# First middle layer: the zeros of the source sums written in small parts, one part a turn

### What does this kernel compute?

```python
def _gat_layer(h, src, dst, Ws, Wd, a_s, a_d, bias):
    xs = (h @ Ws).reshape(N, H, C)          # N = 6250, H = 4, C = 32
    xd = (h @ Wd).reshape(N, H, C)
    alpha_s = jnp.sum(xs * a_s, axis=-1)
    alpha_d = jnp.sum(xd * a_d, axis=-1)
    e = jax.nn.leaky_relu(alpha_s[src] + alpha_d[dst], 0.2)
    emax = jax.ops.segment_max(e, dst, num_segments=N)
    ex = jnp.exp(e - emax[dst])
    denom = jax.ops.segment_sum(ex, dst, num_segments=N)
    alpha = ex / (denom[dst] + EPS)
    out = jax.ops.segment_sum(xs[src] * alpha[:, :, None], dst, num_segments=N)
    return out.reshape(N, H * C) + bias
...
deg = jax.ops.segment_sum(jnp.ones_like(hs, dtype=feats_n.dtype), hs, num_segments=n)
scaled = (deg ** -0.5)[:, None] * feats_n
agg = jax.ops.segment_sum(scaled[ts], hs, num_segments=n)
...
x = _layernorm(x + _L0_gnn_ref(...)); x = _layernorm(x + _L1_gnn_ref(...))
x = _layernorm(x + _L2_gnn_ref(...)); x = _layernorm(x + _L3_gnn_ref(...))
```

### Which lines change?

The zeros of each array are no longer written by one transfer of 50 tiles. In front SyncE writes the last two tiles of each array (48 and 49), and at the end of each of the first 24 turns the two tiles `2i` and `2i + 1` of each. That makes 100 transfers in place of four, with the same bytes. SyncE's loop becomes two loops, over turns 0 to 23 and over those that are left, as the other engines have them. The wait for all zeros stays at the end of the layer and counts all 100.

```diff
--- before.py
+++ after.py
@@ -1673,6 +1673,14 @@
                         def fetch_records(i, b):
                             sp.dma_start(fl[b][:, :, :], slots_of(i, b)).then_inc(fl_in[b], 16)
 
+                        TPT = NTP // HTURNS
+                        assert HTURNS * TPT + TPT == NTP
+
+                        def zero_tiles(j):
+                            for s in range(S):
+                                sp.dma_start(sum_d[s][ds(j * P, TPT * P), :].rearrange("(r p) c -> p r c", p=P),
+                                             bc(zeros, 1, TPT)).then_inc(zeroed, 16)
+
                         for b in range(NB):
                             fetch_rows(0, b)
                             fetch_records(0, b)
@@ -1680,9 +1688,7 @@
                             sp.dma_start(ids, src).then_inc(ids_in, 16)
                             sp.dma_start(w1[:, :, :], w1a).then_inc(w1_in, 16)
                             sp.wait_ge(blank_ok, 1)
-                            for s in range(S):
-                                sp.dma_start(sum_d[s].rearrange("(r p) c -> p r c", p=P),
-                                             bc(zeros, 1, NTP)).then_inc(zeroed, 16)
+                            zero_tiles(HTURNS * TPT)
 
                         if preparing:
                             for to, frm in ((w3[:, :, :], w1cT), (w4[:, :, :], w2a), (bb[:, :], b1b), (b3[:, :, :], b1c),
@@ -1692,8 +1698,7 @@
                             sp.wait_ge(rows4_ok, 1)
                             sp.dma_start(deg_d, degT[:, :, :]).then_inc(deg_out, 16)
 
-                        n = turns_of_batches(sp)
-                        with sp.Fori(0, n) as i:
+                        def turn(i, early):
                             for b in range(NB):
                                 sp.wait_ge(gathered[b], (i + 1) * 16 * SLOTS)
                                 sp.sem_inc(gate_s, 1)
@@ -1701,13 +1706,18 @@
                                 sp.wait_ge(places_read, i * NB + b + 1)
                                 sp.sem_inc(gate_s, 1)
                                 fetch_records(i + 1, b)
+                            if counting and early:
+                                zero_tiles(i * TPT)
+
+                        n = turns_of_batches(sp)
+                        both_loops(sp, n, turn)
                         for b in range(NB):
                             sp.wait_ge(rows_at[b], n * 16 + 16)
                             sp.sem_inc(gate_s, 1)
                             sp.wait_ge(fl_in[b], n * 16 + 16)
                             sp.sem_inc(gate_s, 1)
                         if counting:
-                            sp.wait_ge(zeroed, 16 * S)
+                            sp.wait_ge(zeroed, 16 * S * (HTURNS + 1))
                         if preparing:
                             sp.wait_ge(deg_out, 16)
 
```

### Where does the old version spend its time?

How to read it: one execution, slowest core, us unless ns; L and a number is a source line. 1 busy time by engine, 2 the same in 40 slices (tenths; PEclk the granted TensorE clock), 3 DMA queues, 4 the chain that set the end, 5 groups by cost and what they waited for, 6 DMA issues and landing times. The chain is left out here.

```text
span 8156.8 us, 81423 instructions
## 1 busy us (share of the span) xinstructions
PE 4222.6 (52%) x14438; PEld 2666.4 (33%) x14438; DVE 4880.2 (60%) x10888; ACT 1809.6 (22%) x3758; POOL 5749.7 (70%) x5435
## 2 busy tenths in 40 slices
PE   6278888733333433333333334777777755544442
PEld 5233333323332322222222222333334333333331
DVE  7289898766666545555455555665656555544443
ACT  0423333222222312222222223121112111110002
POOL 1577777637777567777577774777777578888886
PEclk8699999956555655555655557999999877755555
DMA  1543434543333334343333333555555534344444
GB/s 49 170 74 74 73 74 73 61 127 108 102 108 108 87 99 110 109 112 108 98 110 110 109 110 101 168 169 167 169 168 167 127 34 36 36 36 36 36 36 96
DMA packets 673822, 804.66 MB, mean 99 GB/s; under 512 B 312241, under 2 KB 513273, under 8 KB 672600
## 3 DMA queue, kind: packets, MB, share of 16 engines
q0 software_dynamic: 317520, 531.92, 32.3%
q1 hardware_dynamic: 313896, 114.11, 5.5%
q10 hardware_dynamic: 42336, 157.90, 5.4%
HBM read 578.06 MB, written 225.40 MB: 99 GB/s over the span
## 5 line engine op out<-in xcount | busy, mean ns | idle before, releaser
L1726 POOL DMA_INDIRECT big<-table_layer,slot_rows_L x2400 | 2297.3, 957 | 907.7 <-issue 766.0
L2486 POOL DMA_INDIRECT sums_by_source<-big,to x800 | 1265.3, 1582 | 279.8 <-issue 208.3
L1745 PE MATMUL own_ps_L<-of_tile_L,big 50*128 50x16 f32 x1224 | 283.2, 369 | 2074.7 <-DVE fade_L L1881 2064.6
L991 POOL DMA_INDIRECT big<-table_layer,idx_L x912 | 896.8, 983 | 330.1 <-issue 295.1
L2054 POOL DMA_INDIRECT big<-table_layer,rec_m x904 | 869.3, 962 | 275.5 <-issue 269.7
L1745 PEld LDWEIGHTS own_ps_L<-of_tile_L,big 50*128 50x128 f32 x1224 | 271.2, 324 | 2148.2 <-issue 2139.6
L2085 PE MATMUL ps<-big,w 128*128 128x512 f32 x1792 | 864.2, 628 | 0.0
L1083 PE MATMUL sums_L<-h,ident 128*128 128x512 f32 x1344 | 641.1, 622 | 299.8 <-DVE h L1167 299.8
L1902 DVE TENSOR_TENSOR_SCAN big<-h,products_L 128x1122 f32<-128x1122 f32 x300 | 747.4, 2491 | 10.3
L1862 DVE TENSOR_TENSOR z_L<-own_ps_L,big 128x64 f32<-128x64 f32 x150 | 39.1, 261 | 1168.3 <-DMA big<-table_layer,slot_rows_L 1168.3
L2294 PE MATMUL psM<-h,big 128*128 x1600 | 378.6, 411 | 625.3 <-issue 625.3
(11 more groups left out here) (445 smaller groups left out, 7266.0 us busy)
## 6 DMA issues: line engine op xcount, KB each, us to landing
hidden_edge_parts<-big ACTq DMA_DIRECT2D x72, 768.0 KB
hidden_edge_parts<-big ACTq DMA_DIRECT2D x72, 640.0 KB
big<-table_layer,slot_rows_L POOLq DMA_INDIRECT x2400
h<-in_edges ACTq DMA_DIRECT2D x75, 384.0 KB
h<-in_edges ACTq DMA_DIRECT2D x75, 320.0 KB
table_layer<-xr SPq DMA_DIRECT2D x49, 298.0 KB
big<-table_layer,idx_L POOLq DMA_INDIRECT x912
big<-table_layer,rec_m POOLq DMA_INDIRECT x904
```

The source lines that it names most:

```text
L991: G.indirect_dma_start(out=g[b][:, u, s, :], out_offset=None, in_=table, in_offset=bass.IndirectOffsetOnAxis(ap=at, axis=0)).then_inc(gath ...
L1726: G.indirect_dma_start(out=ring[b][:, s, :], out_offset=None, in_=tab1_d[l], in_offset=bass.IndirectOffsetOnAxis(ap=at_rows[b][:, s, R_POS ...
L1745: last = PE.matmul(own_ps[:, c * SLOTS:(c + 1) * SLOTS], own1T[:, c * P:(c + 1) * P], of_tile[b % 2][:, :], start=True, stop=True)
L2486: G.indirect_dma_start(out=sum_d[s], out_offset=bass.IndirectOffsetOnAxis(ap=to[u][:, s:s + 1], axis=0), in_=msg[u][:, s, :], in_offset=No ...
```

### How long did it take before?

| | |
|---|---|
| median of 3 runs | 8156.89 us (8156.69 to 8159.76) |
| profiled execution, own time | 8158.53 us |
| its span in the trace | 8156.8 us |
| GpSimd (POOL) busy | 5749.7 us, 70% |
| VectorE (DVE) busy | 4880.2 us, 60% |
| TensorE (PE) matmuls busy | 4222.6 us, 52% |
| ScalarE (ACT) busy | 1809.6 us, 22% |
| the four zero transfers | 3200 KB each, issued from 1731.4 us on |

### What was expected?

GpSimd's gathers were taken to bound the kernel in the first middle layer. 8156.9 us less 20.2 of wait plus 1 for later gathers gave 8137.7, set to 8137 for some slow gathers going; range 8131 to 8147.

### What happened to the run time?

New time over old: 0.9974, so close to no change.

The changed kernel took 8134.65 us, median of 16 runs (8128.22 to 8141.62), and the kernel before 8154.88 us beside it (16 runs, 8147.66 to 8165.39). The ratio is 0.9974, with a 95% interval of 0.9967 to 0.9981: faster by about 20 us.

What follows compares the result with a forecast made beforehand.

Steps and rivals of the forecast that it cites:

- What bounds the layer: First middle layer: GpSimd's gathers bound the kernel, 0.94 us each plus a 0.31 us gap; VectorE idles for the last ones.
- The term of the sum: Start of the first middle layer: GpSimd's wait for slot rows falls to the usual gap, 20.2 us gained.
- the queue, and not the full engines: SyncE's fetch of slot rows takes 19.70 us to issue because it stands behind the zeros in the same queue.
- What the parts cost: The 24 turns with added zero transfers, 512 KB each: 1 us lost in all, on gathers that land later.
- the strongest way to the other side: Zero transfers hold up gathers each of 24 turns: 1.2 us each gives 8166 us; slower by over 0.2% had chance 0.03.
- The last 0.7 us of the sum: Some slow gathers beside the zeros may go too, taking the forecast from 8137.7 to 8137 us.

### Why was the prediction right?

The main cause: before, SyncE's fetch of slot rows for the second turn stood behind four large transfers of zeros (3200 KB each) in SyncE's own DMA queue. It took 19.70 us to issue, and GpSimd, whose gathers bound the layer, waited 20.47 us for it, once. With the zeros in 25 parts that fetch is issued in 0.38 us, the wait is 0.30 us, and the kernel is faster by 20.2 us (8154.88 to 8134.65 us, ratio 0.9974, 0.9967 to 0.9981). The forecast was 8137 us; 2 us of the difference lie in the kernel before, 8156.89 us when it was made and 8154.88 over 16 runs.

- **What bounds the layer.** The prediction read that GpSimd's gathers do, since they come 1.25 us apart all through while VectorE idles for the last of each batch. It held: an idle stretch of 20.16 us was taken out between the 32nd and the 33rd gather, and the layer, from its first gather to its last, got 19.24 us shorter (1058.33 to 1039.09).
- **The term of the sum.** It took the wait less the usual gap, 20.47 - 0.31 = 20.2 us. Measured: 20.16 us. It was to be had whole because nothing else was near: in the changed kernel no gather at that place waits, for rows, buffers or VectorE, so no second wait came up behind the first.
- **Why it was the queue, and not the full engines.** The prediction only said so, from the fetch's long issue; both readings fitted the trace. Four more kernels, run on another chip beside the kernel before, settled it; ratios are to that one. With the same burst on ScalarE's queue the DMA engines were as full (a share of 1.07, beside 1.03 before), yet SyncE's fetch was issued in 0.35 us, and no fetch of slot rows took over 5.2 us to land; it was ScalarE's next load, now behind the zeros, that took 12.86 us to issue. With two of the four arrays zeroed in one burst in front there was no wait and a ratio of 0.9975; with three, a wait of 5.66 us and 0.9980. Before, the fetch behind the burst was issued at 1789.83, so the burst took some 58 us to leave the queue (13.1 MB from 1731.4 us on, about 226 GB/s), and the rows were there 4 us later. I estimate from this that a burst here costs nothing if it is out of the queue some 4 us before the rows are wanted; the runs with two and with three arrays fit. The Trainium skill, DMA: Bandwidth & Descriptors, section Queues, rings and completion order, says that SyncE and ScalarE each have a ring of their own on the 16 DMA engines, that descriptors are taken in the order of the ring, and that an engine goes round the queues in turn. The traces agree: 19.70 us behind the zeros in the same queue, 0.35 us beside them in another.
- **What the parts cost.** The estimate was 1 us lost in all, on gathers that land later. In the trace of the changed kernel the 24 turns behind the first took 0.34 us more than before and the first two batches 0.58 us more, 0.9 us together. That this is the size of the estimate is luck, since the reason was another: the 0.58 us is one gather whose instruction took 2.10 us beside an operation of VectorE (1.51 us for it before), not a late landing, and 0.34 us between two single traces is not shown to be the parts' doing. With the traffic of the parts doubled the layer grew by 0.8 us more and the kernel by nothing measurable (ratio 0.9973), so the strongest way to the other side, 1.2 us a turn lost to the zeros, didn't come.
- **A step that missed.** The last 0.7 us of the sum (8137.7 to 8137) was put down to slow gathers beside the burst that would go with it. They stayed: before and after, 48 of the layer's gathers are slow, one beside each of VectorE's 48 large 16-bit comparisons, burst or no burst (below). It was too small to matter.

### What carries over to other kernels?

Here a large transfer cost next to nothing by its bytes while the critical engine had work, but it held up what came behind it in its own queue; so look at which small fetch stands behind it, and when that is wanted. The full DMA engines alone did delay something: VectorE could start on the first batch at 1758.40 us before and at 1755.35 after; but GpSimd didn't wait for it. Moving 13.1 MB into parts of 128 KB behind the fetches of each turn won the whole stall, and so did halving the burst (ratio 0.9975, no wait). Moving it to another engine's queue freed the fetch but held up that engine while it issued (37.63 us of ScalarE here), and that turned into a new wait: 5.12 us of the 20 came back that way.

### What did the runs show of the hardware?

In the first middle layer, 48 of GpSimd's 800 gathers take 1.01 to 1.98 us before, and 1.16 to 2.10 us after, in place of 0.94. They start during VectorE's comparison of two 16-bit inputs, 128x2176 (1.33 us), of which the layer has 48, and end 0.79 to 0.82 us after it. The timeline of the kernel before, well behind the burst, and a gather of the third middle layer beside a 32-bit addition of two SBUF tensors:

```profile
1908.89 1.33 DVE L1927 TENSOR_TENSOR big<-big 128x2176 bf16<-128x2176 bf16 x1
1909.05 1.98 POOL L1726 DMA_INDIRECT big<-table_layer,slot_rows_L  x1 [0.30 <-issue]
...
1931.89 1.33 DVE L1927 TENSOR_TENSOR big<-big 128x2176 bf16<-128x2176 bf16 x1
1932.56 1.47 POOL L1726 DMA_INDIRECT big<-table_layer,slot_rows_L  x1 [0.30 <-issue]
```

```profile
3936.67 6.68 DVE L1955 TENSOR_TENSOR xr<-xr,bias 128x6272 f32<-128x6272 f32 x1
3938.95 5.22 POOL L1726 DMA_INDIRECT big<-table_layer,slot_rows_L  x1 [58.53 <-DMA slot_rows_L<-slot_records]
```

VectorE ends at 1910.22 and 1933.22, the gathers at 1911.03 and 1934.03: 0.81 us later both times; in the changed kernel, 1741.70 and 1742.50, 0.80 us; beside the addition, 3943.35 and 3944.17, 0.82 us. The other two middle layers have no such comparisons, and of their 1600 gathers before only two took over 1.05 us: the one above and one of 1.06. Over 500 gathers start during VectorE's products (128x512 f32, one input in SBUF and one in PSUM) and take 0.94 to 0.96 us. No run changed the comparison, so that it holds the gathers is read from the order in time only. The Trainium skill, SBUF — State Buffer, section Who interferes with whom, says that an operation of VectorE with two inputs in SBUF contends with GpSimd's reads; these rows agree with it. Added up, the 48 gathers take 28 us more before, and 29 after, than at 0.94 us each, in the layer that GpSimd bounds, which is more than the change won; what of it could be had was not tried.
